# Graph-network layer with routed experts: node chunks reordered, one-hots moved to ScalarE, node weights loaded behind x

**Trace summary.** One profiled execution on the slowest core, in us unless ns is written; L12 is line 12 of the kernel. 1 busy time (PEld: TensorE's weight loads), 2 busy tenths in 40 slices (PEclk: granted clock), 3 DMA queues, 4 the chain that ended last, 5 costly groups with the idle time before them and its releaser, 6 DMA issues.

```text
span 859.9 us, 15940 instructions
## 1 busy us (share of the span) xinstructions
PE 742.4 (86%) x3736; PEld 400.2 (47%) x3736; DVE 667.7 (78%) x1913; ACT 461.0 (54%) x1343; POOL 492.0 (57%) x495
## 2 busy tenths in 40 slices
PE   0696659999999999999999999999986379999994
PEld 0572234444444444444444444444564256676662
DVE  7899929999999999999999999999676922222220
ACT  0387936666766666666666666666532402222221
POOL 9210067777777777777777777775000024556653
PEclk9997969999999999999999999999998569999998
DMA  9347623334434434434444333346144547655551
GB/s 194 75 109 199 184 57 105 105 105 130 130 107 133 132 107 131 133 107 142 124 120 135 112 109 104 104 104 114 50 158 160 167 150 194 142 113 102 98 104 14
DMA packets 56892, 104.50 MB, mean 122 GB/s; under 512 B 11735, under 2 KB 29491, under 8 KB 56605
## 3 DMA queue, kind: packets, MB, share of 16 engines
q0 software_dynamic: 28560, 65.87, 29.7%
q1 hardware_dynamic: 26943, 37.85, 15.4%
q10 hardware_dynamic: 1352, 0.34, 0.2%
HBM read 83.24 MB, written 19.58 MB: 120 GB/s over the span
## 4 chain that ended last, share of the span: by engine, by line
PE 38%; DVE 28%; issue 12%; DMA 7%; ACT 7%; DVEq 3%; POOL 2%; ACTq 1%; POOLq 0%; SPq 0%
PE ps L1453 7%; PE ps L1567 6%; PE ps L1586 6%; PE ps L1439 5%; PE ps L1431 5%; DVE big L1132 4%; DVE big L1100 4%; DVE big L1105 4%; DVE big L1103 3%; DVE big L1109 3%; ACT big L840 3%; DMA out_dram<-big,sidx 2%; ACT big L793 2%; DMA x<-in_x_dram 2%; DMA big<-node_tab,big 2%
## 5 line engine op out<-in xcount | busy, mean ns | idle before, releaser
L643 POOL DMA_INDIRECT big<-node_tab,big x185 | 197.7, 1069 | 56.3 <-issue 43.9
L1453 PE MATMUL ps<-big,onehot 128*64 128x256 f32 x1480 | 200.3, 391 | 14.8 <-ACT onehot L851 13.2
L1439 PE MATMUL ps<-wf,big 128*128 128x512 f32 x370 | 201.5, 627 | 2.8 <-DVE big L1078 2.3
L840 ACT ACTIVATE big<-big 128x128 f32<-128x128 f32 x555 | 181.0, 391 | 12.9 <-DVE big L1100 12.8
L1453 PEld LDWEIGHTS ps<-big,onehot 128*64 128x64 f32 x1480 | 93.8, 136 | 157.8 <-issue 111.0
L633 POOL DMA_INDIRECT big<-edge_tab,idx x144 | 135.9, 944 | 43.9 <-issue 23.8
L1132 DVE TENSOR_TENSOR big<-big,ps 128x512 f32 x185 | 125.5, 678 | 1.3 <-DVE big L1132 0.4
L1105 DVE TENSOR_TENSOR big<-ps,big 128x384 f32<-128x384 f32 x185 | 101.4, 548 | 0.0
L674 POOL DMA_INDIRECT big<-y_tab,eidx x35 | 34.3, 980 | 108.5 <-DVE eidx L1291 98.2
L820 ACT COPY big<-ps 128x128 f32<-128x128 f32 x47 | 12.5, 265 | 150.6 <-PE ps L1423 147.7
L686 POOL DMA_INDIRECT out_dram<-big,sidx x35 | 55.4, 1583 | 59.0 <-ACT big L937 23.8
(11 more groups left out here) (264 smaller groups left out, 1107.8 us busy)
## 6 DMA issues: line engine op xcount, KB each, us to landing
big<-in_L_ffn_w_dram SPq DMA_DIRECT2D x32, 512.0 KB, 5.0
big<-zero SPq DMA_DIRECT2D x1, 5120.0 KB, 31.3
big<-node_tab,big POOLq DMA_INDIRECT x185, 3.6
edge_tab<-big SPq DMA_DIRECT2D x1, 2380.0 KB
big<-edge_tab,idx POOLq DMA_INDIRECT x144, 2.4
x<-in_x_dram SPq DMA_DIRECT2D x1, 2240.0 KB
node_tab<-big SPq DMA_DIRECT2D x10, 224.0 KB
out_dram<-x SPq DMA_DIRECT2D x10, 224.0 KB
```

The source lines that it names most:

```text
L643: nc.gpsimd.indirect_dma_start(xg[:, slot, :, :].rearrange("p a c -> p (a c)"), None, node_tab, bass.IndirectOffsetOnAxis(ap=rec_u[:, m4, ...
L840: ins = nc.scalar.activation(msg[:, t, 5 + i, :], msg[:, t, 8, :], ACT.Copy, scale=rec[:, m4, t, R_U + i:R_U + i + 1])
L1439: mm(ps[:, t % 2, :], h[:, b, 128 * t:128 * t + 128], wf2[:].rearrange("p g c -> p (g c)"), start=True, stop=False)
L1453: ins = mm(ps[COLS * half:COLS * half + COLS, 2 + t, 256 * part:256 * part + 256], lanes, msg[:, t, 4 * half + 2 * part:4 * half + 2 * par ...
```

**Starting point.**

- median of 3 runs: 859.92 us (858.34 to 860.37)
- profiled execution: 861.64 us, its span 859.9 us
- busy: TensorE (PE): 742.4 us, 86%
- busy: VectorE (DVE): 667.7 us, 78%
- busy: GpSimd (POOL): 492.0 us, 57%
- busy: ScalarE (ACT): 461.0 us, 54%
- mean granted TensorE clock: 0.955 of full speed
- ScalarE's DMA queue (q10): 1352 packets, 0.34 MB, 0.2% of 16 engines' span
- L1453, sums of messages on TensorE: 200.3 us busy, 14.8 us idle before them, 13.2 us put down to ScalarE L851

**Task.**

```
x = x + gnn(layernorm(x), src, dst, edge_attr_20, ...)
x = x + ffn(layernorm(x)[None], w_gating, w1, w2)[0]

def gnn(x, idx_i, idx_j, f_ij, rcut_ij, r_ij, ...):
    xs, xv = x[:, :C] @ W_in2f_s, einsum('nci,cf->nfi', x[:, C:], W_in2f_v)   # per node
    sj, vj = xs[idx_j], xv[idx_j]                                             # per edge
    h = softplus(f_ij @ Wf1 + bf1) - log(2)
    W = (h @ Wf2 + bf2) * rcut_ij[:, None]
    x_ij = concatenate([s2 * W[:, :2*F], v2 * W[:, 2*F:4*F], ...], axis=1)
    agg = segment_sum(x_ij, idx_i, num_segments=n)                            # per node again
    S = softplus(agg[:, :2*F] @ W1_s) - log(2)
    V = einsum('nmi,mc->nci', agg[:, 2*F:8*F], W1_v)
    return concatenate([S @ W2_s, einsum('nci,cd->ndi', V, W2_v)], axis=1)
```

**Change tried.** Six edits are made together. In the chunk stage VectorE readies the next chunk's inputs (`copy_vT`, `softplus`) before it adds the outputs of the chunk before (`add_outputs`); ScalarE waits for the scalar product alone (`s_sp1`) and no longer for the vector product too. In the edge loop the one-hots are made by ScalarE as relu(1 - |lane - node|) and then weighted, all of a step's tiles together (`weights_of`), in place of VectorE's comparison (`lanes_of`) and the scattered `weigh`; the block stands between `scaled(q, m4, 2)` and `copy_features`. The softplus's relu is written back into its PSUM bank, so the next hidden product waits for `s_h`. ScalarE's loads of the node weights are issued after `s_zeros`, and `bf1` comes first. GpSimd's last sums for `xw` wait for the second-last but one step of the edge sort.

```diff
@@ GpSimd, front
             pool.wait_ge(s_xwp, NC)
+            pool.wait_ge(s_invmm, STEPS - 2)
             link(g_.tensor_tensor(xw_parts[:, :, 0:2, :], xw_parts[:, :, 0:2, :], xw_parts[:, :, 2:4, :], ALU.add))
@@ ScalarE, front
+            act.dma_start(bf1[:], bf1_in.rearrange("(c a) -> c a", a=1)).then_inc(s_winf, 16)
+            act.wait_ge(s_zeros, 1)
             act.dma_start(winx[:, 0, 0:C], win_s).then_inc(s_winf, 16)
...
-            act.dma_start(bf1[:], bf1_in.rearrange("(c a) -> c a", a=1)).then_inc(s_winf, 16)
-            act.wait_ge(s_zeros, 1)
@@ ScalarE, edge loop
-                nc.scalar.activation(sp_t[:, 2, :], ps[:, 7, :], ACT.Relu, bias=bf1[:, 0:1]).then_inc(s_hread, 1)
+                nc.scalar.activation(ps[:, 7, :], ps[:, 7, :], ACT.Relu, bias=bf1[:, 0:1])
...
-            def weigh(q, m4, t):
...
+            def weights_of(q, m4, n4):
+
+                count = REST if is_last(q) else HALF
+                act.wait_ge(s_recin[m4], 64 * n4 + 16 * count)
+                wait_if(act, s_scat, HALF * (q - 1))
+                to = onehot[:, HALF * (m4 % 2):HALF * (m4 % 2) + count, :]
+                for t in range(count):
+                    ins = nc.scalar.activation(lanes[:, t, :], iota_f[:, 0:COLS], ACT.Abs, scale=-1.0,
+                                               bias=rec[:, m4, t, R_SRC:R_SRC + 1])
+                ins.then_inc(s_lanes, 1)
+                act.wait_ge(s_lanes, 2 * q + 1)
+                nc.scalar.activation(lanes[:, HALF:HALF + count, :], lanes[:, 0:count, :], ACT.Relu, scale=-1.0,
+                                     bias=1.0).then_inc(s_lanes, 1)
+                act.wait_ge(s_lanes, 2 * q + 2)
+                for t in range(count):
+                    nc.scalar.activation(to[:, t, :], lanes[:, HALF + t, :], ACT.Copy,
+                                         scale=rec[:, m4, t, R_W:R_W + 1]).then_inc(s_onehot, 1)
...
             def step(q, m4, n4, n2):
                 scaled(q, m4, 0)
-                weigh(q, m4, 2)
-                weigh(q, m4, 3)
                 scaled(q, m4, 1)
                 softplus_exp(q + 1)
                 softplus_ln(q + 1)
                 scaled(q, m4, 2)
+                weights_of(q + 1, (m4 + 1) % 4, n4 + (m4 + 1) // 4)
+                if not isinstance(q, int) or PEEL - 2 <= q < PEEL:
+                    copy_index(q, m4)
                 if not beyond(q + 2):
                     copy_features(q + 2)
                 scaled(q, m4, 3)
-                weigh(q + 1, (m4 + 1) % 4, 0)
-                if not is_last(q + 1):
-                    weigh(q + 1, (m4 + 1) % 4, 1)
-                if not isinstance(q, int) or PEEL - 2 <= q < PEEL:
-                    copy_index(q, m4)
@@ ScalarE, chunks
-                act.wait_ge(s_sv, c + 1)
+                act.wait_ge(s_sp1, c + 1)
@@ VectorE, edge loop
-                v.scalar_tensor_tensor(h[:, b, :], sp_t[:, 2, :], -LN2, sp_t[:, 0, :], ALU.add, ALU.add).then_inc(s_h, 1)
+                v.scalar_tensor_tensor(h[:, b, :], ps[:, 7, :], -LN2, sp_t[:, 0, :], ALU.add, ALU.add).then_inc(s_h, 1)
...
-            def lanes_of(q, m4, n4):
...
-                        lanes_of(q + 1, (m4 + 1) % 4, n4 + (m4 + 1) // 4)
@@ VectorE, chunks: the operations keep their bodies and are called in this order
+            def chunk(c, b, n, more):
+                if c:
+                    add_outputs(c - 1)
+                if more(2):
+                    copy_aT(c + 2, b)
+                if more(1):
+                    copy_vT(c + 1, 1 - b)
+                    softplus(c + 1, 1 - b)
             copy_aT(0, 0)
             copy_aT(1, 1)
+            copy_vT(0, 0)
+            softplus(0, 0)
             each(NC, chunk)
+            add_outputs(NC - 1)
@@ TensorE
-                wait_if(pe, s_hread, q)
+                wait_if(pe, s_h, q)
...
-                mm(ps[:, 7, 0:P], w1[:, 0, 1, :], aT[:, b, 4, :], start=False, stop=True)
+                mm(ps[:, 7, 0:P], w1[:, 0, 1, :], aT[:, b, 4, :], start=False, stop=True).then_inc(s_sp1, 1)
```

More of the change, by code:

```diff
@@ L332, in build @@
         s_hmm = sem("s_hmm")
-        s_hread = sem("s_hread")
         s_act = sem("s_act")
@@ L351, in build @@
         s_sv = sem("s_sv")
+        s_sp1 = sem("s_sp1")
         s_spa = sem("s_spa")
@@ L859, in _ @@
             copy_features(1)
-            weigh(0, 0, 0)
-            weigh(0, 0, 1)
+            weights_of(0, 0, 0)
             def step(q, m4, n4, n2):
                 scaled(q, m4, 0)
-                weigh(q, m4, 2)
-                weigh(q, m4, 3)
                 scaled(q, m4, 1)
@@ L1172, in copy_aT, with copy_vT @@
                               ps[:, (2 * c) % 3, :].rearrange("p (m h n) -> p h m n", m=4, h=2)[:, :, :, 0:BIG]).then_inc(s_aTv, 1)
-            def chunk(c, b, n, more):
+            def copy_vT(c, b):
                 dve.wait_ge(s_sv, c + 1)
@@ L1178, in chunk, with softplus, add_outputs @@
                 v.tensor_copy(vT[:, b, :, :], ps[:, 4 + c % 3, P:4 * P].rearrange("p (i n) -> p i n", i=3)).then_inc(s_vT, 1)
-                if more(2):
-                    copy_aT(c + 2, b)
+            def softplus(c, b):
                 dve.wait_ge(s_spa, c + 1)
                 v.scalar_tensor_tensor(spT[:, b, :], sT[:, 2, :], -LN2, sT[:, 0, :], ALU.add, ALU.add).then_inc(s_spT, 1)
+            def add_outputs(c):
                 dve.wait_ge(s_o, c + 1)
-                xc = x[:, bass.ds(c, 1), :].rearrange("p o d -> p (o d)")
+                xc = x[:, c, :]
                 of_v = ps[0:P, 4 + c % 3, 0:3 * CW].rearrange("p (i d) -> p i d", i=3)
@@ L1192, in chunk @@
                 dve.wait_ge(s_x1, c + 1)
-                v.bn_stats(stats[:, bass.ds(c, 1), :].rearrange("p o s -> p (o s)"), xc).then_inc(s_dve, 1)
+                v.bn_stats(stats[:, c, :], xc).then_inc(s_dve, 1)
+            def chunk(c, b, n, more):
[6 more added lines that the diff above has]
+                    softplus(c + 1, 1 - b)
             copy_aT(0, 0)
             copy_aT(1, 1)
+            copy_vT(0, 0)
+            softplus(0, 0)
             each(NC, chunk)
+            add_outputs(NC - 1)
             chain[0] += NC
```

**Predicted.** It took TensorE to bound the edge loop, a TensorE-VectorE circle the chunks, and x's load the front. Sum: 860 - 5 (chunks) - 1 (x) - 1.5 (slow patch) = 852.5 us, range 846 to 857.5.

**After the run.** Run time went down by 1.2%.

The changed kernel took 849.97 us, median of 4 runs (849.31 to 852.13), against 860.01 us before in the same comparison: a ratio of 0.9881, 95% interval 0.9856 to 0.9906, or 10.2 us less by the ratio (8.1 to 12.4).

What follows compares the result with a forecast made beforehand.

Steps and rivals of the forecast that it cites:

- the front's 2.5 us: Front: about 1 us from moving part of ScalarE's load queue behind x, about 1.5 us from moving GpSimd's sums for `xw`.
- nine waits of 0.55 us: Chunk stage: TensorE waits for `spT`; readying the next chunk first cuts 4.39 us to about 3.84, 5 us in all.
- relieving VectorE of its comparison: Edge loop: TensorE bounds the 10.5 us step, so taking the comparison off VectorE was expected to gain nothing.
- ScalarE's new block of an estimated 2.7 us: Edge loop: `weights_of` fits ScalarE's 3.38 us idle time ahead of `copy_features`, with some half a microsecond to spare.
- 1 us for x: Front: x's load of 17.32 us sets the path; moving part of ScalarE's weight queue behind it may give 1 us.
- the slow patch of VectorE near 63 us: Front: one-hot took 0.98 us in place of 0.29, guessed from GpSimd's `xw` sums; moving them gives about 1.5 us.
- The step that failed: Front: GpSimd's sums for `xw`, moved to where TensorE is waited for, give back about 1.5 us.

**Why the prediction's time held, and which of its steps did not.**

The predicted time was 852.5 us, in a range of 846 to 857.5; measured were 849.97 us. The direction and the main cause, the order of VectorE's work in the chunks, were right. That the total came out so near is in part luck, because errors cancelled: the chunks gave 3 us more than forecast and the edge loop some 2 to 3 us that were not forecast, while the front's 2.5 us did not show.

**The chunks are the main cause, and they give more than was forecast.** The forecast was that TensorE waits in each chunk for a softplus that VectorE finishes only after adding the former chunk, and that readying the next chunk first frees nine waits of 0.55 us, 5 us in all. With VectorE's new order alone in the kernel before, the spacing of the chunks fell from 4.38 to 3.56 us and the kernel took 851.85 us, a ratio of 0.9890 (0.9857 to 0.9923); with ScalarE's earlier start added it stayed 3.56 us. So the order is the cause. The size was off: the stage takes 39.7 us, where the old order takes 47.9 us with TensorE at full clock, so the term is 8.1 us. Two things were left out. First, the idle time that the profile shows before a matmul counts from the modelled end of the matmul ahead of it. From the start of the last product to the start of the waiting matmul it took 1.35 us before (634.33 to 635.68) and takes 0.63 us after (624.77 to 625.40), 0.72 us less where 0.55 us was shown; and the two groups that follow the wait took 1.08 us before the next transposition and take 0.98 us now. Together that is the 0.82 us per chunk, 5.7 us over seven spacings. Second, the waits are not all alike. The last two chunks have no further totals to transpose, and with the old order at full clock TensorE waited there for 0.83 and 2.52 us; now it waits 1.24 us ahead of the very last. These two spacings, taken at VectorE's additions, fell from 3.77 and 3.76 us to 2.69 and 2.45 us, another 2.4 us.

**The clock in the last chunk.** In the profile of before, TensorE worked for only 2.28 of the last chunk's 4.80 us, behind the wait of 2.52 us, at a mean granted clock of 0.64 of full speed, that is with part of it at the lower level of 1.2 GHz. Of the five profiles with the old order, three show a lower clock there (4.80, 4.80 and 4.36 us at 0.64, 0.60 and 0.84), and two took 3.76 us at a granted clock of 1.00. With the new order the last spacing was 2.45 us in all three kernels that have it. The order may thus keep the clock up as well, for as much as 1.0 us; so few profiles do not show it. The Trainium skill, in "TensorE: Matmul & The Clock Gate", Part 1, calls the throttled state the default, which activity releases. The trace of the kernel after agrees: the granted clock is 1.00 to the end of the stage where TensorE is kept busy through its chunks, and 0.50 in the 24 us of gating behind it, where TensorE was busy for 8.24 us. This clock in the last chunk and a lower one at the start of the stage (0.81, where the kernel after has 1.00, but the kernel with VectorE's order alone 0.82) account for the difference between 10.4 us in the two profiles and the 8.1 us of the order.

**The edge loop: the steady part was right, the conclusion was not.** It was forecast that relieving VectorE of its comparison brings nothing, since TensorE sets the step, and that ScalarE's new block of an estimated 2.7 us fits into its idle time. The block takes 2.6 us and leaves 1.0 us, and a steady step is 10.53 us in every kernel. But what held for a step near 400 us was carried over to the whole loop. The first ten steps were not TensorE's: they took 107.0 us where ten steady ones take 105.3 us. In the last nine of them VectorE was busy for 92.3 of 97.3 us and waited the other 5.0 us for gathered rows, so it had no time to make up for a late gather. With the loop's edits alone the ten steps took 105.1 us, and the kernel 857.69 us, a ratio of 0.9962 (0.9946 to 0.9979).

About one gather in a step took 1.4 to 1.8 us in place of 0.95, when it was issued while VectorE made `h` from two operands in SBUF. With one of these operands in PSUM no gather took over 1.2 us, against 40 of 185 before, and the ten steps took 105.5 us. The Trainium skill, in "SBUF — State Buffer", section "Who interferes with whom", says that a VectorE instruction with two SBUF inputs contends with a GpSimd instruction that reads SBUF. The trace agrees for the long operation that makes `h` (0.68 us), with 1.53 us against 0.95 us; beside VectorE's short operations on two SBUF operands (0.34 to 0.39 us) a gather at 192.20 us in the kernel before kept its 0.95 us. The stretched gathers may not be all: with the one-hots alone moved, 40 of 185 stayed over 1.2 us and the ten steps still took 105.1 us. But the long ones in these steps shrank too, to at most 1.41 us, so how much VectorE's smaller load does by itself stays open.

**The front gave nothing that the runs show.** Forecast were 1 us for x, behind which the node weights now load, and 1.5 us for the slow patch of VectorE near 63 us. The patch did come from GpSimd's sums for `xw`: they ran at 63.30 us, where VectorE's one-hot took 0.98 us in place of 0.29, and with the sums moved it is gone. The step that failed is that the new place costs nothing. The sums run at 101 us now, again beside one-hots that TensorE waits for (1.44 us in place of 0.56), its clock falls to 0.50 behind that wait, and this part of the sort took 44.8 us in place of 42.1 us with the front's edits alone. And TensorE now waits for the node weights: their load is issued at 17.20 us, and the first slot product, which had not waited for them, starts behind them at 29.25 us. Whether x lands earlier is not shown: the first layer norm, which waits for it, stood at 26.6 to 26.7 us in the two profiles with the edit, and between 26.67 and 30.35 us in the six without. With the front's edits alone the kernel took 861.43 us, a ratio of 1.0007 (0.9984 to 1.0030). No run took them out of the changed kernel, so what they give beside the loop's edits stays open.

**The loss in the experts' stage is not shown to be the change's.** From the list of the experts' rows to the end it took 2.2 us longer after than before. In the kernel after, TensorE had a granted clock of 0.79 from 724.5 to 728.5 us, and one token tile took 3.46 us after a wait for eight matmuls that took 1.99 us after a like wait before. The stage varied between 167.5 and 169.8 us over eight kernels, with long and with short chunks alike.

Measured alone, the chunks' edits gave 0.74%, the loop's 0.38% and the front's -0.07%. They add up to 1.05%, and the whole is 1.19% with an interval of 0.94 to 1.44%: nothing large is left unexplained. How the loop's and the chunks' shares divide to better than about two microseconds stays open.

**What to carry to other kernels.**

Where an engine in a pipeline makes the next stage's input only after finishing the former item's output, turn the order round, and count the gain from start to start of the waiting instruction, not from the idle time shown before it. A stage's limit read from a steady step need not hold for its first steps: look for the steps that are longer than the steady one, and what they wait for. Moving a contending operation helps only if the place it moves to has nothing on the path beside it.

**What the runs showed of the hardware.**

GpSimd's work and VectorE's stretch each other in both directions. An indirect gather of 0.95 us took up to 1.76 us beside VectorE's making of `h` and its comparison, both on two SBUF operands, and up to 1.43 us where the comparison was gone; a VectorE one-hot of 0.29 us took 0.98 us beside a GpSimd addition of 0.86 us. The strongest case seems to stand in the front of both kernels, where GpSimd's selections for the identity and the triangle take 3.58 and 7.25 us and end with VectorE's long operations beside them (9.49 and 16.70 us, where VectorE's comparison ends at 9.34 and its scan at 16.61 in the kernel before), while the same kind of selection takes 0.29 us a little later. In GpSimd's rows of the kernel after:

```profile
5.91 3.58 POOL L570 TENSOR_SCALAR_AFFINE_SELECT ident<-ident 128x128 f32<-128x128 f32 x1 [0.16 <-POOL ones L568]
9.45 7.25 POOL L573 TENSOR_SCALAR_AFFINE_SELECT tri<-tri 125x125 f32<-125x125 f32 x1
...
20.11 0.29 POOL L587 TENSOR_SCALAR_AFFINE_SELECT step_diff<-step_diff 128x128 f32<-128x128 f32 x1
```

It is these 7.25 us that put the zeros, and with them the new place of the node weights' loads, at 17.20 us. That VectorE's operations cause this is read from their ends, and was not tried.
